# The gate's three f16 parts made by VectorE behind the running sum, in four steps, in place of GpSimd's five

### What is the reference?

```python
def attn(x, ...):                       # x: 32 x 256 x 128, 8 heads of 128
    q, k, v = projections of x
    g = -softplus(x @ Wg.T + bg)        # the gate, one value a head and position
    lam = softplus(x @ Wdl.T + Lparam)  # one weight a head, position and level
    G = cumsum(g, axis=1)
    scores = q @ k.T / sqrt(128)
    decay = exp(G[t] - G[s])            # for s <= t
    A = scores * decay * lam[level(t - s)]
    out = (A @ v) @ Wo.T + x
    return layernorm(out)
x = x + attn(layernorm(x)) + top1_of_8_experts(layernorm(x))
```

### What does the change do?

The three parts leave GpSimd's stream and stand in VectorE's, directly behind the running sum of the same block and so ahead of the row statistics and of the statistics of the block before. The product and the sum of the second step become one instruction, so there are four steps and four counts of the semaphore. GpSimd also loses the waits on its row transfers that stood ahead of its parts.

```diff
--- before.py
+++ after.py
@@ -37,7 +37,7 @@
 TA = -(-T // TW)
 TP = TA * TW
 NPL, NPG = 2, 3
-NGS = 5
+NGS = 4
 VR = TW * NPL * LV
 GR = VR + NPG
 KR = GR + TW
@@ -1063,6 +1063,21 @@
                     dve.wait_ge(gpart_step, NGS * c)
                 nc.vector.tensor_tensor_scan(gsum[GP:ZR, :], ones[GP:ZR, :], zz[GP:ZR, :], 0.0, ALU.mult, ALU.subtract).then_inc(scan_done, 1)
 
+            def gate_parts(c):
+
+                dve.wait_ge(scan_done, c + 1)
+                if not (isinstance(c, int) and c == 0):
+                    dve.wait_ge(vsent, 32 * c)
+                g, rest = gsum[GP:ZR, :], grest[GP:ZR, :]
+                nc.vector.tensor_scalar(pg[GP:ZR, 0, :], g, 1.0 / G_SCALE, None, ALU.mult).then_inc(gpart_step, 1)
+                dve.wait_ge(gpart_step, NGS * c + 1)
+                nc.vector.scalar_tensor_tensor(out=rest, in0=pg[GP:ZR, 0, :], scalar=-G_SCALE, in1=g, op0=ALU.mult,
+                                               op1=ALU.add).then_inc(gpart_step, 1)
+                dve.wait_ge(gpart_step, NGS * c + 2)
+                nc.vector.tensor_copy(pg[GP:ZR, 1, :], rest).then_inc(gpart_step, 1)
+                dve.wait_ge(gpart_step, NGS * c + 3)
+                nc.vector.tensor_tensor(pg[GP:ZR, 2, :], rest, pg[GP:ZR, 1, :], ALU.subtract).then_inc(gpart_step, 1)
+
             def parts(c, first=False):
 
                 dve.wait_ge(vhigh_done, c + 1)
@@ -1118,6 +1133,7 @@
                 one, two = left >= 1, left >= 2
                 if one:
                     softplus_scan(c)
+                    gate_parts(c)
                 if stats:
                     row_stats(b + 1, FIRST + STEP * b, STEP)
                 if not first:
@@ -1269,6 +1285,7 @@
             minus_abs(0)
             z_out(None, range(4))
             softplus_scan(0)
+            gate_parts(0)
             turn(None, "T1", 1)
             parts(0, True)
             gates_out(None, 0)
@@ -1325,24 +1342,6 @@
 
                 nc.gpsimd.tensor_tensor(idle[:], idle0[:], idle0[:], ALU.add)
 
-            def gate_parts(c):
-
-                pool.wait_ge(scan_done, c + 1)
-                if not (isinstance(c, int) and c == 0):
-                    pool.wait_ge(vsent, 32 * c)
-                g, rest = gsum[GP:ZR, :], grest[GP:ZR, :]
-                const = lambda n: consts[GP:ZR, n:n + 1].broadcast_to([H, T])
-                nc.gpsimd.tensor_tensor(pg[GP:ZR, 0, :], g, const(4), ALU.mult).then_inc(gpart_step, 1)
-                pool.wait_ge(gpart_step, NGS * c + 1)
-                nc.gpsimd.tensor_tensor(rest, pg[GP:ZR, 0, :], const(5), ALU.mult).then_inc(gpart_step, 1)
-                pool.wait_ge(gpart_step, NGS * c + 2)
-                nc.gpsimd.tensor_tensor(rest, g, rest, ALU.add).then_inc(gpart_step, 1)
-                pool.wait_ge(gpart_step, NGS * c + 3)
-                nc.gpsimd.tensor_tensor(pg[GP:ZR, 1, :], rest, const(6), ALU.add).then_inc(gpart_step, 1)
-                pool.wait_ge(gpart_step, NGS * c + 4)
-                nc.gpsimd.tensor_tensor(pg[GP:ZR, 2, :], rest, pg[GP:ZR, 1, :], ALU.subtract).then_inc(gpart_step, 1)
-                pool.wait_ge(gpart_step, NGS * c + 5)
-
             def send_rows(b):
 
                 n = b - SENT0
@@ -1405,16 +1404,6 @@
                     pool.wait_ge(xnb_done, b + 3)
                 if not half and (not isinstance(b, int) or 1 <= b <= STATS):
                     shifts(b, FIRST - STEP + STEP * b, STEP)
-                elif isinstance(b, int) and b == NB - 2:
-                    pool.wait_ge(res_done, NB - 6)
-                if not (isinstance(b, int) and b == NB - 1):
-                    if not half and (not isinstance(b, int) or SENT0 < b < HALF):
-                        for q in range(SENDS):
-                            pool.wait_ge(row_out[q], 16 * (b - SENT0))
-                    if isinstance(b, int) and b == HALF:
-                        for q in range(SENDS):
-                            pool.wait_ge(row_out[q], 16 * (HALF - SENT0 - (q == SENDS - 1)))
-                    gate_parts(b + 1)
                 if half:
                     fetch_rows(b - 1)
                 elif not isinstance(b, int) or SENT0 <= b < HALF:
@@ -1430,8 +1419,6 @@
             stage_x(0)
             pool.wait_ge(misc_full, nth(None, "T0") + 1)
             stage_x(1)
-            pool.wait_ge(xnb_done, 2)
-            gate_parts(0)
             pool.wait_ge(w_in, W_IN)
             body(0, 0, 0, False, first=True)
             body(1, 0, 1, False)
```

### Where does the old version spend its time?

The page is one execution under the profiler, slowest core; times in us unless marked ns, Lnnn a source line. Parts: engine busy times, 40 slices in busy tenths (PEclk is TensorE's granted clock), DMA queues, the critical chain, the costliest instruction groups (busy, mean ns, idle before and its releaser), DMA issues.

```text
span 838.4 us, 24753 instructions
## 1 busy us (share of the span) xinstructions
PE 786.7 (94%) x7083; PEld 715.3 (85%) x7085; DVE 576.2 (69%) x1372; ACT 552.8 (66%) x1646; POOL 400.6 (48%) x637
## 2 busy tenths in 40 slices
PE   6898998999999999979999999899999999999993
PEld 6797888888888888869999999788899899999883
DVE  3227998888878877754555555676787887787861
ACT  2347777888888887745554555676676777776761
POOL 0011446777677666530000000257666777776775
PEclk9669999999999999999999999999999999999997
DMA  8212355433333342232222222023333323333331
GB/s 265 73 45 81 87 138 154 126 102 101 105 109 114 99 125 79 73 98 55 58 62 58 60 60 60 24 77 88 98 91 107 94 84 88 106 90 107 94 96 38
DMA packets 101593, 76.90 MB, mean 92 GB/s; under 512 B 9400, under 2 KB 91309, under 8 KB 101555
## 3 DMA queue, kind: packets, MB, share of 16 engines
q1 hardware_dynamic: 97459, 67.91, 28.8%
q0 software_dynamic: 4096, 8.53, 3.6%
HBM read 41.54 MB, written 34.86 MB: 91 GB/s over the span
## 4 chain that ended last, share of the span: by engine, by line
PE 68%; DVE 10%; DMA 10%; issue 5%; ACT 4%; SPq 1%; DVEq 1%; POOL 0%; ACTq 0%; POOLq 0%
PE acc L684 11%; PE arg L739 9%; PE misc L545 6%; PE misc L547 5%; PE misc L546 5%; DMA gates_by_part<-pg 5%; PE arg L656 5%; PE acc L749 4%; PE sc L545 4%; PE misc L749 4%; DMA val<-gates_by_part 4%; PE sc L546 4%; PE sc L547 4%; PE acc L585 3%; ACT expo L878 2%
## 5 line engine op out<-in xcount | busy, mean ns | idle before, releaser
L878 ACT ACTIVATE expo<-arg,negG 128x128 f32<-128x128 f32 x768 | 209.1, 385 | 61.2 <-PE arg L656 59.7
L684 PE MATMUL acc<-u,att 128*128 128x128 f32 x1536 | 189.5, 277 | 0.0
L684 PEld LDWEIGHTS acc<-u,att 128*128 128x128 f32 x1536 | 179.4, 192 | 0.2
L934 ACT ACTIVATE att<-arg,b1t 128x128 f32<-128x128 f32 x288 | 82.3, 369 | 84.4 <-PE arg L739 84.4
L1086 DVE TENSOR_TENSOR att<-sc,expo 128x512 f32<-128x512 f32 x192 | 123.1, 683 | 12.9 <-ACT expo L878 11.3
L802 ACT CAST z_p<-misc 128x512 fp32r<-128x512 f32 x128 | 75.2, 587 | 56.3 <-PE misc L547 48.8
L1039 DVE TENSOR_TENSOR z_p<-misc,z_p 128x512 fp32r<-128x512 f32 x128 | 85.3, 686 | 32.2 <-ACT z_p L802 31.7
L1322 POOL COPY xnb<-xn_all 128x256 f32 (+1 forms) x32 | 13.3, 416 | 191.0 <-DMA y_by_slot<-got 173.4
L656 PEld LDWEIGHTS arg<-val,level 117*128 117x128 f16 x2144 | 64.9, 96 | 20.9 <-issue 19.1
L739 PE MATMUL arg<-att,expo 128*128 128x128 f32 x576 | 81.6, 286 | 1.2 <-DVE att L1250 1.1
L545 PE MATMUL sc<-z_p,xT_p 128*128 128x512 f32 x192 | 81.8, 426 | 0.4 <-DVE att L1086 0.3
(11 more groups left out here) (156 smaller groups left out, 1677.0 us busy)
## 6 DMA issues: line engine op xcount, KB each, us to landing
values_by_level<-p SPq DMA_DIRECT2D x32, 435.4 KB
val<-values_by_level SPq DMA_DIRECT2D x32, 435.4 KB
rows_by_slot<-rowst SPq DMA_DIRECT2D x3, 1584.0 KB, 9.0
expo<-rows_by_slot SPq DMA_DIRECT2D x72, 66.0 KB, 1.8
y_by_slot<-got SPq DMA_DIRECT2D x72, 64.0 KB, 1.6
out<-base SPq DMA_DIRECT2D x32, 128.0 KB, 1.9
wstage<-in_w SPq DMA_DIRECT2D x1, 2048.0 KB, 11.9
base<-in_x SPq DMA_DIRECT2D x32, 64.0 KB, 1.9
```

The lines of the kernel that those rows point to most:

```text
L684: mm = nc.tensor.matmul(acc[:, qt, :], att[:, n, h, :], u[:, ks, h * D:(h + 1) * D], start=(h == 0 and n < 2), stop=(h == H - 1 and n != 1))
L878: ins = nc.scalar.activation(expo[:, m, h, :].rearrange("p (a c) -> p a c", a=2), arg[:, :, h, :], ACT.Exp, bias=negG[:, k, ks, h:h + 1])
L934: nc.scalar.activation(hT[:, q % 2, t * P:(t + 1) * P], arg_bank[q % 2][:, t * P:(t + 1) * P], ACT.Silu, bias=b1t[:, bass.ds(e, 1), t]).th ...
```

### What were the times without the change?

| what | us |
|---|---|
| time, median of 3 (lowest to highest) | 836.67 (836.38 to 841.11) |
| the profiled execution: time, span | 840.17, 838.4 |
| busy PE, DVE, ACT, POOL | 786.7, 576.2, 552.8, 400.6 |
| 105 to 285 us (180.00): busy PE, DVE, POOL | 172.50, 153.01, 120.29 |
| 535 to 838 us (303.00): busy PE, DVE, POOL | 284.53, 220.13, 208.71 |
| mean granted TensorE clock | 0.971 of full speed |

### What was expected?

It took TensorE, busy 94% of the span, to bound the kernel. 836.7 plus 2 to 3 us, less a little for row transfers no longer meeting the value store, gave 838.5 us; range 831 to 847.

### What happened to the run time?

Change in run time: +1.1%.

| | us |
|---|---|
| the kernel before, median of its 4 runs | 836.52 |
| with the change, median of 4 runs (lowest to highest) | 846.48 (845.23 to 849.33) |
| ratio, 95% interval | 1.0113 (1.0084 to 1.0143) |
| profiled execution with the change: time, span | 845.45, 843.6 |

The change makes the kernel about 9 us slower. The profiled execution of the kernel before was among its slower ones (840.17 where the median is 836.52), so the two profiles show 5.2 us of it.

A forecast was written before the change was run, and what follows sets the result against it.

The forecast's parts named there:

- the likeliest outcome: Whole kernel: a time within 1% of the kernel before, chance 0.68; slower by over 1% had 0.21, faster 0.11.
- making the parts sooner: Gate parts: their store goes out at 212.14, behind the level values' store, so making them sooner buys no time.
- The added steps: VectorE, blocks with row statistics: four dependent steps at 0.55 us each, with the wait for the scan about 2.1 us a block.
- The stall that goes away: VectorE's L1012, L1015, L1091 and L1094 no longer last as long as GpSimd's gate operations: 1.7 us a block removed.
- The net: Added steps less stall: +0.4 us a block, +5 us over 12 blocks, half hidden by TensorE's work: +2 to +3 us.
- GpSimd's earlier work: Indirect transfers come about 3.5 us sooner and behind the experts run beside the load of val: 0 to +4 us in all.
- The other side: Stall ends, new steps cost under 0.55 us each, value store runs free of row transfers: 829 us.

### Why the prediction had the direction and missed the larger part

Forecast: 838.5 us, slower by less than 1% as the likeliest.

**The outcome and its cause.** The kernel became 1.13% slower (1.0084 to 1.0143), 846.5 us against 836.5. The larger part of it, 0.70%, is work of GpSimd that nobody moved on purpose: rid of its five gate steps, GpSimd reaches its three steps on y and base 3.4 us earlier in the block, counted from the running sum (9.63 us behind its start instead of 13.06), and makes them beside VectorE's parts of the values, which stretch from 1.03 us to 1.4 to 1.5 us (medians). With the change kept and only these three steps made to wait for the parts, the kernel took 840.7 us, 0.43% above the kernel before (0.22 to 0.64%) instead of 1.13%. That run shows that the early steps cost 0.70%; the path by which they do is read from the traces, and only behind the experts is it the stretched parts (below). The smaller part, the 0.43% that stays, some 3.6 us, is by subtraction VectorE's four steps less the stall that they replace; no run has these two terms alone.

That the time lies inside the range of 831 to 847 us is partly luck. It does so by half a microsecond, the likeliest outcome (within 1%, at 0.68) did not come true by the median, and the room at the upper end was meant for another mechanism.

**That making the parts sooner buys nothing.** Right. The store of pg goes out behind the store of the level values in both kernels (0.48 us behind it in both profiles).

**The added steps, forecast at 2.1 us a block.** Too high (and four times the 0.55 us of the estimate is 2.2 us, before any wait for the scan). They are 0.31, 0.42, 0.29 and 0.42 us long and put 1.67 us between the running sum and the row statistics. The two that read one tensor and write f16 are shorter than the 0.42 us instruction that the estimate was taken from.

**The stall that goes away, forecast at 1.7 us a block.** Right in kind and nearly in size. With the gate's parts on neither engine, L1012, the first product of the row statistics with two inputs, falls from 0.60 to 0.18 us (median) and the kernel took 830.9 us, 0.74% under the kernel before. With GpSimd's five steps kept beside VectorE's four, it took 870.9 us. The distance from block to block was 18.80 us before, 17.94 with neither, 20.25 with both, 19.06 with the change. Against the kernel before the stall was worth 0.86 us, against the kernel with both 1.19 us, so less than its length, as the forecast had it: the 17.94 us are also what a block takes behind the experts with only the y and base steps held back, where TensorE is busy for 150.00 of 150 us. The Trainium skill, in "SBUF — State Buffer", section "Who interferes with whom", says that a VectorE instruction with two SBUF inputs contends with a GpSimd instruction that reads SBUF. The Trainium skill says in the same page's section "Summary: rules for kernel authors" that the second of the two to be issued blocks fully until the first has ended. The trace agrees: in the kernel before, L1012 from 202.25 to 202.85 beside GpSimd's step from 202.22 to 202.83. Four one-input instructions of the row statistics (L1007) take 0.87 us together with or without GpSimd's row copy (0.73 us) beside them.

**The net, forecast at +0.4 us a block and +2 to +3 us in all.** About right in size: +0.26 us a block by the distances of the regular blocks, and +3.6 us by the time that was left with the y and base steps held back. The one profile of that kernel, of an execution 1.6 us under its median, has +1.6 us in the twelve blocks with row statistics.

**GpSimd's earlier work, forecast as 0 to +4 us through transfers that meet the load of val.** This is the step that failed. The sum of 838.5 us took it as nothing and left it to the range, which the measured 846.5 us just fits (831 to 847); it is the larger term, 5.8 us (1.13% less 0.43%, of 837 us), and its mechanism is another one. The row transfers do come earlier, but they did no harm that shows: with them as early as in the change the kernel still fell to 840.7 us, and TensorE's wait for val behind the experts was 0.4 us. In the last block with a load of val the load took 3.82 us in the change and 3.77 us with GpSimd held back. What lay in the rows and was passed over was the second instruction of VectorE that GpSimd can stop. The prediction priced the stall at the place that GpSimd left, and not at the place it moved to. One such block can be read off the chain that ended last, the change first, then the change with all of GpSimd's later work held back:

```profile
805.34 1.43 DVE p L1086
...
806.78 0.33 SPq L465
...
807.16 3.81 DMA gates_by_part<-pg
...
811.39 3.82 DMA val<-gates_by_part
...
815.26 0.76 PE arg L656 x23
```

```profile
800.48 0.97 DVE p L1086
...
801.47 0.33 SPq L465
...
801.85 4.00 DMA gates_by_part<-pg
...
805.91 0.30 SPq L471
...
806.27 3.77 DMA val<-gates_by_part
...
810.08 0.77 PE arg L656 x23
```

The pieces are: start, us, what. The parts of the values stand 1.43 us on the chain instead of 0.97. The store behind them is 0.19 us shorter in the change, so from the start of the parts to TensorE's first product on val it is 9.92 us instead of 9.60.

**How the excess spreads.** By the running sums of the profiles (means of two each for the kernel before and the change, one for the change with the y and base steps held back), in us:

| from running sum to running sum | before | change | y and base steps held back |
|---|---|---|---|
| block 1 to 13, with row statistics | 229.8 | 233.5 | 231.4 |
| 13 to 16 | 57.0 | 56.8 | 56.2 |
| 16 to 17, with the experts | 186.4 | 186.5 | 185.2 |
| 17 to 31 | 253.3 | 254.5 | 251.8 |
| 31 to the end | 46.8 | 48.4 | 47.8 |

Against the kernel before, the change loses 3.7 us in the blocks with row statistics, where the four steps stand on VectorE ahead of the copy of U0, 1.2 us between 17 and 31 and 1.6 us at the end. That is some 6 of the 9 us; the other 3 are in no profile.

Behind the experts the hold takes back 1.5 and 3.9 us of the change's two profiles between 17 and 31, and nearly all of it stands in one place: from the start of TensorE's last product ahead of val to the start of its first on val it is 0.11 us in each of 13 blocks with the hold, 1.5 us in all, and 2.9 and 5.2 us in all in the two profiles of the change. There the mechanism is the stretched parts in front of val, and they take away what the change would give: with the hold these blocks are 1.5 us shorter than before.

In the blocks with row statistics stretched parts cost nothing that shows: a block whose parts take 1.58 us lasts 19.06 us, and one whose parts take 1.03 us with the hold 19.05. What costs there is another meeting, in three blocks of one profile and one of the other: where GpSimd's row copy starts just ahead of VectorE's fourth gate step, that step takes 1.0 us instead of 0.42 and the block 19.65 us instead of 19.06.

```profile
261.19 0.73 POOL L1357 COPY rowst<-xn_all 128x660 f32 x1
261.21 1.00 DVE L1079 TENSOR_TENSOR pg<-grest,pg 8x256 f16<-8x256 f32 x1
```

With the y and base steps held back, this step never took over 0.422 us, though the row copy wasn't held: it came 2.35 us behind the running sum's start in blocks 5 to 12, where the long blocks of the change have 1.95 to 1.97. That the shift alone does it wasn't tried by itself. For the 1.3 us between 16 and 17, which the kernel before takes too, no row was found that explains them.

**The other side, forecast at 829 us.** The stall ended and the new steps were cheaper than 0.55 us, and the store of pg did run shorter (3.73 us from its issue to the load's, where it was 4.57). In the blocks with row statistics it brought no gain, since TensorE waits there for VectorE's copy of U0 (11.0 and 8.4 us from 60 to 330 us in two profiles, 3.9 and 4.1 before). The 829 us lie outside the forecast's own range of 831 to 847.

### What carries over to other kernels?

Taking work from an engine moves everything that stands behind it in its stream: before moving it, list the other engine's instructions at the times at which that stream will now run, and look in the trace for operations that are long there when the two meet and short when they don't. Where the engine that became free has slack, as GpSimd had here (304 us busy of 844), one wait that keeps its later work where it was takes more than half of the loss back: 840.7 us instead of 846.5, where the kernel before takes 837. And before work is put on an engine, try it in thought at two places of its stream; with GpSimd as free in both, the change costs 9 us with the four steps ahead of the copy of U0 and 13 us with them behind the parts of the values.

### What did the runs show of the hardware that was not expected?

The same four VectorE instructions on 8 partitions took 1.4 us where GpSimd made descriptors or small steps, and 2.6 us (medians) beside its steps on base and got. Instructions that read one tensor are among the stretched ones: the third of the four, a cast, took 0.72 us instead of 0.29, and with the gate's parts on neither engine a one-input instruction on 128 x 4 took 0.75 us instead of 0.16 beside GpSimd's row copy of 0.73. VectorE's parts of the values, 72 x 258 with two inputs, took 1.03 us alone and up to 1.59 us beside GpSimd's steps of 0.73 us. It goes both ways: GpSimd's third step (L1385) took 1.01 us beside the parts, where it takes 0.73 alone.
